# Decoder layer on one core: mask and scores as one entry of TensorE's order, MLP weights last in the first transfers, a new order of all tiles

### What does this kernel compute?

```python
x = x + self_attention(layernorm(x))            # 16 heads of 16, causal mask, softmax, output projection
x = x + cross_attention(layernorm(x), ctx, mask)  # biases, scores clipped at +-50, softmax, output
                                                # projection, times a scale, then layernorm, gamma, beta
x = x + bitlinear(silu(a) * b, w_down)          # a, b = split(bitlinear(layernorm(x), w_gate_up))
# bitlinear(x, w): w / mean(|w|) rounded to -1, 0, 1; rows of x rounded to 8-bit whole numbers by
# their own largest value; product, then scaled back. w_gate_up is 2048 x 256, w_down 256 x 1024.
```

### What was edited?

All 16 tiles get a new order on all engines, and with it new banks and a new set of waits. On TensorE the three entries `do_mask(n)`, `do_scores0(n)` and `do_scores1(n)` become one. The loads of x for tiles 2 to 5 are issued ahead of the MLP weights (before: tiles 2 and 3 ahead of them, 4 and 5 behind), and the context of tile 2 moves to ScalarE's queue. GpSimd writes the ones of the value tiles before the causal mask. Two small buffers (`bvT`, `bv_sides`) lie inside `hr(0)`. The body of the operations stays as it was.

```diff
-            def do_mask(n):
-                masks(SC_A[n])
-
-            def do_scores0(n):
+            def do_scores(n):
                 pe.wait_ge(sems["kbd0_ready"], n + 1)
...
-                scores(SC_A[n], qT(n), kbd(n), 0, False)
-
-            def do_scores1(n):
-                scores(SC_A[n], qT(n), kbd(n), 1, False)\
-                    .then_inc(sems["scores1_done"], 1)
+                [masks(SC_A[n]), scores(SC_A[n], qT(n), kbd(n), 0, False), scores(SC_A[n], qT(n), kbd(n), 1, False)][-1]\
+                    .then_inc(sems["scores_done"], 1)
...
             load("wo1", w_sb["wo1"], wo1)
+            load_x(2)
             load("wq2", w_sb["wq2"], wq2)
-            load_x(2)
-            load_x(3)
+            for n in (3, 4, 5):
+                load_x(n)
             load("wgu", wgu_f, wgu)
             load("wdn", wdn_f, wdn)
-            sp.dma_start(ctx_sb(2)[:], ctxT[2]).then_inc(ctx_loaded[2], 16)
...
             load("wo2", wo2)
-            act.dma_start(ctx_sb(1)[:], ctxT[1]).then_inc(ctx_loaded[1], 16)
+            for n in (1, 2):
+                act.dma_start(ctx_sb(n)[:], ctxT[n]).then_inc(ctx_loaded[n], 16)
```

The start of TensorE's list, after the 64 matmuls of `hold_clock`, which stay:

```diff
-            do_k2(0); do_xn_t_A(0); do_v2(0); do_q1(0); do_v1(0); do_k1(0); pe.wait_ge(sems["v2_b_ready"], 1)
-            do_xn_t_A(1); do_mask(0); pe.wait_ge(sems["v1_11_ready"], 1); do_v2(1); do_scores0(0); do_q1(1)
-            do_scores1(0); pe.wait_ge(sems["v2_b_ready"], 2); do_v1(1); do_xn_t_A(2); do_k1(1)
...
+            do_xn_t_A(0); do_q1(0); do_v1(0); do_k1(0); do_xn_t_A(1); do_k2(0); pe.wait_ge(sems["v1_01_ready"], 1)
+            do_v2(0); do_scores(0); pe.wait_ge(sems["v2_b_ready"], 1); do_q1(1); do_v1(1)
+            pe.wait_ge(sems["kT1_ready"], 1); do_xn_t_A(2); do_k1(1); pe.wait_ge(sems["sub1_done"], 1); do_k2(1)
+            do_p_t_0(0); do_p_t_1(0); do_v2(1); do_pvA(0); pe.wait_ge(sems["v1_00_ready"], 2); do_scores(1)
...
```

Before, stage B's scores of tile 0 (`do_stB(0)`) come behind stage A's scores of tile 11, and the first MLP matmuls (`do_up1(0)`) follow stage B's scores of tile 3. After the change `do_stB(0)` comes behind stage A's scores of tile 3, and `do_up0(0)` behind those of tile 7. The end of TensorE's list:

```diff
-            do_o_t_B(14); pe.wait_ge(sems["h1_done"], 13); do_h_t(11); do_yB(14); do_o_t_B(15); do_down(11)
-            do_yB(15); pe.wait_ge(sems["fin_ready"], 12); do_xq_t(13); do_up0(13)
-            pe.wait_ge(sems["yD_ready"], 16); do_up1(13); do_h_t(12)
-            hold_clock(17, 6)
-            do_down(12)
-            hold_clock(41, 6)
-            do_xq_t(14); do_up0(14); do_up1(14); do_xq_t(15)
-            hold_clock(26, 6)
-            pe.wait_ge(sems["h0_done"], 15); do_up0(15); pe.wait_ge(sems["h1_done"], 15); do_up1(15); do_h_t(13)
-            hold_clock(17, 6)
-            do_down(13)
-            hold_clock(11, 6)
-            pe.wait_ge(sems["h1_done"], 16); do_h_t(14)
...
+            pe.wait_ge(sems["fin_ready"], 12); do_up0(13); do_pvB(15); do_h_t(12); do_o_t_B(15); do_down(12)
+            do_yB(15)
+            hold_clock(40, 7)
+            do_xq_t(14); do_h_t(13); do_up1(14); do_up0(14); do_down(13); do_xq_t(15); do_up1(15)
+            pe.wait_ge(sems["h0_done"], 15); do_up0(15)
+            hold_clock(73, 7)
+            pe.wait_ge(sems["h0_done"], 16); do_h_t(14)
             hold_clock(15, 7)
             do_down(14); do_h_t(15)
             hold_clock(15, 7)
```

More of the change, by code:

```diff
@@ L42, in score_set @@
     return tuple(first + step * k for k in range(PC))
[L47 to L60, removed]
@@ L67 @@
[L67 to L71, removed]
+XT_A = (0, 2, 3, 5, 2, 6, 6, 5, 2, 5, 0, 5, 6, 6, 7, 4)
+QK_1 = (0, 1, 7, 2, 2, 6, 6, 7, 5, 4, 0, 5, 3, 4, 1, 5)
+V_1 = (1, 2, 4, 7, 4, 7, 5, 2, 7, 0, 5, 7, 2, 2, 1, 7)
+SC_A = tuple(score_set(*k) for k in ((4, 1), (0, 1), (3, 1), (3, 1), (2, 1), (1, 1), (0, 1), (3, 1), (0, 1), (4, 1), (0, 1), (1, 1), (3, 1), (3, 1), (0, 1), (1, 1)))
+PT_0 = (5, 1, 2, 0, 7, 7, 7, 7, 0, 7, 0, 0, 2, 0, 6, 6)
@@ new lines @@
+PT_1 = (6, 0, 1, 3, 0, 6, 0, 2, 1, 6, 6, 5, 4, 0, 5, 7)
+PV_A = (6, 1, 7, 0, 6, 1, 0, 7, 0, 7, 0, 2, 6, 0, 6, 5)
+OT_A = (6, 1, 7, 0, 0, 1, 0, 0, 0, 4, 0, 2, 6, 2, 6, 5)
+Y_A = (6, 7, 7, 0, 6, 4, 0, 7, 6, 6, 5, 2, 5, 2, 6, 5)
+XT_B = (0, 0, 1, 0, 7, 6, 0, 6, 0, 5, 0, 2, 0, 7, 0, 7)
+Q_2 = (0, 1, 0, 1, 7, 1, 7, 6, 0, 5, 5, 2, 0, 0, 0, 7)
+K_2 = (3, 4, 2, 7, 5, 1, 1, 3, 1, 1, 7, 1, 2, 5, 6, 2)
+V_2 = (1, 7, 3, 6, 7, 6, 7, 6, 3, 7, 1, 0, 0, 7, 0, 5)
+SC_B = tuple(score_set(*k) for k in ((3, 1), (4, 1), (2, 1), (1, 1), (0, 1), (3, 1), (0, 1), (0, 1), (1, 1), (1, 1), (3, 1), (0, 1), (3, 1), (1, 1), (0, 1), (4, 1)))
@@ new lines @@
+PV_B = (1, 1, 0, 6, 5, 7, 5, 1, 0, 0, 1, 6, 5, 0, 4, 4)
+OT_B = (1, 1, 7, 6, 5, 0, 0, 1, 0, 5, 1, 6, 5, 0, 4, 4)
+Y_B = (1, 1, 1, 1, 0, 0, 0, 2, 5, 5, 3, 0, 5, 0, 4, 4)
+XQT = (7, 4, 7, 7, 4, 5, 0, 7, 5, 2, 5, 6, 4, 2, 4, 2)
+UP_0 = ((2, 1), (1, 2), (2, 3), (3, 2), (7, 4), (2, 3), (5, 6), (3, 0), (7, 5), (2, 7), (0, 7), (6, 7), (0, 1), (3, 1), (3, 0), (0, 3))
+UP_1 = ((3, 4), (4, 6), (4, 5), (4, 5), (1, 2), (7, 6), (7, 1), (7, 2), (0, 1), (3, 4), (1, 2), (0, 1), (5, 6), (2, 0), (4, 1), (2, 6))
@@ L74, in decoder_layer @@
+H_T = (4, 6, 6, 6, 1, 1, 7, 7, 7, 7, 5, 3, 5, 5, 0, 3)
+DOWN = (4, 6, 4, 6, 6, 7, 7, 7, 7, 5, 5, 3, 5, 5, 0, 3)
+W_SUM = 1
+BV_T = 7
+BV_Y = 7
 def decoder_layer(nc, xs, ctxT, mask, wq1, wk1, wv1, wo1, wq2, wk2, wv2, wo2, vectors, wgu, wdn,
@@ L132, in decoder_layer @@
         fin = ring("fin", [P, C])
-        bvT, bv_sides = sb("bvT", [P, CC, P]), sb("bv_sides", [P, 2, P])
+        bvT, bv_sides = (hr(0)[:, k * C:(k + 1) * C].rearrange("p (c t) -> p c t", c=CC) for k in range(2))
         psum = ctx.enter_context(nc.psum_tensor("psum", [P, 8 * BANK], F32))
@@ L259, in _, with causal_mask, first_ones @@
             pool.wait_ge(s_const, 1)
-            def mask_and_first_ones():
-                for z in (causal_q, vA(0), vA(1)):
-                    pool.memset(z[:], 0.0).then_inc(s_pchain, 1)
+            def causal_mask():
+                step(pool.memset(causal_q[:], 0.0))
+                for b in range(NB):
+                    v = causal_q[b * S:(b + 1) * S, :].rearrange("q (h k) -> q h k", k=S)
+                    ins = pool.affine_select(out=v, in_=v, compare_op=ALU.is_ge, fill=-BIG, base=0,
+                                             pattern=[[0, 2 * P // S], [-1, S]], channel_multiplier=1)
+                    if b == 0:
+                        step(ins)
+                ins.then_inc(s_causal, 1)
+                pool.wait_ge(s_causal, 1)
+            def first_ones():
+                for n in range(2):
+                    pool.memset(vA(n)[:], 0.0).then_inc(s_pchain, 1)
                     done[0] += 1
                 pool.wait_ge(s_pchain, done[0])
[L266 to L269, removed]
                 for n in range(2):
@@ L332, in do_rstdC @@
                     .then_inc(sems["rstdC"], 1)
-            mask_and_first_ones()
+            first_ones()
+            causal_mask()
             do_vepsA(0); do_rstdA(0)
@@ new lines, in _ @@
+            do_rstdA(9); do_clip(3); do_vepsD(2); do_rstdD(2); do_vepsB(4); do_rstdB(4); do_x1b(4); do_vepsD(3)
+            do_rstdD(3); do_vepsA(10); do_rstdA(10); do_vepsC(2); do_rstdC(2); do_clip(4); do_vepsB(5)
+            do_rstdB(5); do_vepsA(11); do_rstdA(11); do_vepsD(4); do_rstdD(4); do_clip(5); do_vepsB(6)
+            do_rstdB(6); do_vepsD(5); do_vepsA(12); do_rstdA(12); do_vepsB(7); do_rstdB(7); do_clip(6)
+            do_vepsA(13); do_rstdA(13); do_x1b(5); do_rstdD(5); do_vepsD(6); do_vepsC(3); do_rstdC(3); do_clip(7)
@@ new lines, in _ @@
+            do_vepsD(10); do_rstdD(10); do_vepsC(9); do_rstdC(9); do_clip(11); do_vepsB(12); do_rstdB(12)
+            do_vepsD(11); do_x1b(12); do_rstdD(11); do_vepsC(10); do_rstdC(10); do_clip(12); do_vepsC(11)
+            do_rstdC(11); do_vepsD(12); do_rstdD(12); do_x1b(13); do_vepsB(13); do_rstdB(13); do_vepsC(12)
+            do_rstdC(12); do_clip(13); do_x1b(14); do_vepsB(14); do_rstdB(14); do_vepsD(13); do_rstdD(13)
+            do_vepsC(13); do_rstdC(13); do_clip(14); do_x1b(15); do_vepsB(15); do_rstdB(15); do_vepsD(14)
@@ L359, in _ @@
+            do_rstdD(14); do_clip(15); do_vepsC(14); do_rstdC(14); do_vepsD(15); do_rstdD(15); do_vepsC(15)
+            do_rstdC(15)
         @block.scalar
@@ L388, in do_qT @@
                 act.wait_ge(sems["k1_done"], n + 1)
-                act.activation(qT(n)[:], bank(QK_1[n])[:, 0:C].rearrange("p (c b q) -> p c b q", c=CC, b=NB), ACT.Copy)\
-                    .then_inc(sems["qT_ready"], 1)
+                act.activation(qT(n)[:], bank(QK_1[n])[:, 0:C].rearrange("p (c b q) -> p c b q", c=CC, b=NB), ACT.Copy)
             def do_kbd0(n):
@@ L415, in do_v1_10 @@
                 act.wait_ge(sems["v1_done"], n + 1)
-                act.activation(vA(n)[0 * S:1 * S, 1, :, 0 * D:1 * D], value_half(n, 1, 0), ACT.Copy)
+                act.activation(vA(n)[0 * S:1 * S, 1, :, 0 * D:1 * D], value_half(n, 1, 0), ACT.Copy)\
+                    .then_inc(sems["v1_10_ready"], 1)
             def do_v1_11(n):
@@ L467, in do_qbd10 @@
                 act.activation(qbd(n)[:, 1, :, 0, :], bank(Q_2[n])[:, 1 * P:2 * P].rearrange("p (b q) -> p b q", b=NB),
```

(126 more changed lines are left out.)

510 lines of the change are left out of this document (177 added, 333 removed).

### Where does the old version spend its time?

How to read it: one execution, slowest core, us unless ns; L and a number is a source line. 1 busy time by engine, 2 the same in 40 slices (tenths; PEclk the granted TensorE clock), 3 DMA queues, 4 the chain that set the end, 5 groups by cost and what they waited for, 6 DMA issues and landing times.

```text
span 305.7 us, 9493 instructions
## 1 busy us (share of the span) xinstructions
PE 286.7 (94%) x3813; PEld 230.2 (75%) x3832; DVE 241.6 (79%) x696; ACT 215.3 (70%) x469; POOL 91.5 (30%) x187
## 2 busy tenths in 40 slices
PE   6779999999999999999999999999999999979885
PEld 6657889778787788786878877878877768746664
DVE  2419999864665427969899789998999999999992
ACT  2517689677678787768857868879687687866364
POOL 7302033310201025710561323334454242453100
PEclk9979999999999999999999999999999999999999
DMA  7970010100000000100110000101001010000001
GB/s 231 416 283 2 1 39 10 29 19 6 32 2 2 3 19 18 36 2 19 36 38 19 18 2 19 38 22 32 19 20 36 17 38 3 18 19 19 17 3 51
DMA packets 8683, 12.67 MB, mean 41 GB/s; under 512 B 1088, under 2 KB 7232, under 8 KB 8384
## 3 DMA queue, kind: packets, MB, share of 16 engines
q1 hardware_dynamic: 7488, 10.23, 9.8%
q10 hardware_dynamic: 1152, 1.85, 1.6%
HBM read 9.97 MB, written 2.10 MB: 39 GB/s over the span
## 4 chain that ended last, share of the span: by engine, by line
PE 73%; DVE 8%; ACT 7%; DMA 5%; issue 3%; SPq 2%; POOL 1%; DVEq 0%; ACTq 0%
PE psum L616 22%; PE psum L622 15%; PE psum L628 12%; PE psum L644 6%; PE psum L669 6%; PE psum L653 5%; PE psum L661 5%; DMA xin<-in_xs 5%; ACT hr L534 2%; PE psum L635 2%; ACT hT L539 1%; SPq L198 1%; ACT expB L507 1%; ACT th L524 1%; DVE negmax L1052 1%
## 5 line engine op out<-in xcount | busy, mean ns | idle before, releaser
L1052 DVE TENSOR_REDUCE negmax<-psum 128x16 f32<-128x1024 f32 x16 | 19.5, 1219 | 17.7 <-PE psum L644 17.7
L669 PE MATMUL psum<-wgu_q,xqT 128*128 128x512 bf16 x109 | 28.3, 379 | 3.7 <-ACT xqT L518 1.9
L311 POOL TENSOR_SCALAR probB<-expB,hi_all 128x1024 f32<-128x1024 f32 x16 | 18.0, 1122 | 33.8 <-ACT expB L507 33.8
L669 PEld LDWEIGHTS psum<-wgu_q,xqT 128*128 128x128 bf16 x128 | 11.6, 98 | 12.3 <-ACT xqT L518 1.9
L534 ACT ACTIVATE hr<-hh,codedc,hsc 128x1024 f32<-128x1024 f32 x16 | 19.8, 1235 | 1.5 <-DVE hsc L1247 1.3
L306 POOL TENSOR_TENSOR x1b<-x,vectors_sb 128x256 f32<-128x256 f32 x16 | 11.7, 732 | 28.9 <-DVE x L1139 18.8
L661 PEld LDWEIGHTS psum<-vB,probB 128*64 128x64 f32 x512 | 16.2, 138 | 5.0 <-issue 2.0
L628 PE MATMUL psum<-ident,probA 128*128 128x128 f32 x128 | 19.6, 281 | 0.0
L661 PE MATMUL psum<-vB,probB 128*64 128x34 f32 x512 | 18.0, 225 | 1.5 <-POOL probB L311 1.5
L507 ACT ACTIVATE expB<-psum 128x1024 f32<-128x1024 f32 x16 | 16.4, 1027 | 4.0 <-PE psum L644 3.9
L316 POOL TENSOR_SCALAR vepsD<-mvD 128x1 f32<-128x1 f32 x16 | 5.8, 360 | 43.4 <-DVE mvD L1126 43.4
(11 more groups left out here) (153 smaller groups left out, 826.6 us busy)
## 6 DMA issues: line engine op xcount, KB each, us to landing
xin<-in_xs SPq DMA_DIRECT2D x16, 128.0 KB, 2.1
wgu_f<-in_wgu SPq DMA_DIRECT2D x1, 2048.0 KB, 14.1
out<-fin SPq DMA_DIRECT2D x16, 128.0 KB, 1.7
ctx_sb<-in_ctxT SPq DMA_DIRECT2D x14, 128.0 KB, 2.1
wdn_f<-in_wdn SPq DMA_DIRECT2D x1, 1024.0 KB, 15.9
vectors_sb<-in_vectors ACTq DMA_DIRECT2D x1, 514.5 KB, 8.1
wv<-in_wv ACTq DMA_DIRECT2D x2, 256.0 KB, 5.2
wk<-in_wk SPq DMA_DIRECT2D x2, 256.0 KB, 4.9
```

The costliest lines, as they stand in the source:

```text
L311: pool.tensor_scalar(probB(n)[:], expB(n)[:], hi_all[:, n:n + 1], E_LO, ALU.min, ALU.max)\
L669: last = pe.matmul(bank(k), x[:, c, :], wgu_q[:, c, f0:f0 + HALF], start=(c == 0), stop=(c == CC - 1))
L1052: dve.tensor_reduce(negmax(n)[:].rearrange("p (r m) -> p r m", r=PC), score_rows(SC_A[n]), AX.X, ALU.max, negate=True)\
```

### How long did it take before?

| what | value |
|---|---|
| median of 3 runs | 309.13 us (307.77 to 309.27) |
| the profiled execution's own time | 307.53 us |
| its span | 305.7 us |
| TensorE busy | 286.7 us (94%) |
| VectorE busy | 241.6 us (79%) |
| ScalarE busy | 215.3 us (70%) |
| GpSimd busy | 91.5 us (30%) |
| DMA, all queues | 12.67 MB |
| chain that ended last | TensorE 73%, VectorE 8%, ScalarE 7%, DMA 5% |

### What was predicted before the run?

TensorE, busy 94%, was taken to bound most of the span, with VectorE full in the tail. 309.1 less 3.0 (head) less 1.0 (tail) plus 0.4 (middle) gave 305.5 us, range 300.5 to 310.5 us.

### What happened to the run time?

Change in run time: -3.0%.

| what | before | after |
|---|---|---|
| median | 309.20 us (307.77 to 311.73) | 299.68 us (299.40 to 301.75), 4 runs each |
| ratio | 1 | 0.9698, 95% interval 0.9621 to 0.9774 |
| the profiled execution's own time | 307.53 us | 299.68 us |
| its span | 305.7 us | 297.9 us |
| TensorE busy | 286.7 us (94%) | 282.1 us (95%) |

The kernel became 3.0% faster, 9.5 us by the medians and 7.8 us by the spans of the two profiled executions.

A forecast was written before the change was run, and what follows sets the result against it.

The forecast's parts named there:

- The losses named in the head: Head: TensorE waits 1.89 us for a context tile, 1.74 us for the third normalised tile; low clock costs 1.3 us.
- I give back 2 us: Head: weight sums wait for a later landing and the first score chain has little beside it; 3.0 us net gain.
- A second term: Head: 5.0 us of TensorE waits and low clock counted as open to win, 3.0 us of it as gained.
- The context tile's wait: Head: TensorE's 1.89 us wait for a context tile, open to win with the second context tile read later.
- The middle: Middle: almost no idle time to win; merging mask and scores takes away some freedom, 0.4 us lost.
- The tail: Tail: earlier cross attention and MLP leave two tiles' MLP, not three, after the last output projection; 1 us gained.
- The strongest way to a slower kernel: From the third tile: one late item holds TensorE in each of 16 tiles, 5.6 us, ending at 311.1; slower: 0.19.

### Why was the prediction wrong in size?

It forecast 305.5 us and a faster kernel; the direction was right and the time, 299.68 us, fell below the range. The main cause of the outcome is the head. In the kernel before, VectorE idled 7.83 us for one x tile issued behind 3 MB of MLP weights, and a context tile on the other queue landed late beside these weights. TensorE lost waits and clock by it. With only the x loads of tiles 4 and 5 moved ahead of the weights, the kernel before took 302.16 us instead of 309.95 us, 7.8 us (2.5%) of the 3.0% that the whole change gave.

- The losses named in the head, 5.0 us in all (1.89 us for a context tile, 1.74 us for the third normalised tile, 1.3 us at a low clock), were the right ones. At 32 us the kernel after had about 5.8 us more of TensorE's work behind it, an estimate good to about 1 us.
- "I give back 2 us", for weight sums that wait for a later landing and a thin first score chain, is the step that failed. Almost nothing was given back. The first weight sum began at 20.92 us after a wait of 0.28 us, VectorE's output for the transposes at 24.83 us came in time, and TensorE was busy 7.99 and 7.77 us of the two 8 us stretches from 16 us on. What the new start costs is one wait of 0.56 us at 9.05 us.
- A second term was mis-sized: the sum took the head's loss from one execution, and that one, at 307.53 us, was the fastest on record of the kernel before. The four executions beside the kernel after had a median of 309.20 us, so the medians differ by 9.5 us where the spans of the two profiled executions differ by 7.8 us. The part of the loss that changes from run to run was not in the sum. In fourteen further executions of the kernel before the mean granted clock was 0.982 to 0.994 and the time 308.06 to 311.18 us; with the x loads first it was 1.000 in all four and the time 301.76 to 302.43 us. The clock is not all of it: at the same 0.994 the kernel before took 307.53 to 309.68 us. Nor is the kernel after free of it: one of its four executions, at 0.994, took 301.75 us. What else varies stays open.
- The context tile's wait was to go because the entry was moved back, and that works: in the kernel after with the x loads put back, the tile lands at 16.2 us and is read at 19.10 us without a wait. But the wait goes even with the entry in place: with only the x loads moved, that load landed 8.6 us after its issue instead of 11.1 us, as the 2 MB weight load on the other queue started 1 us later. Moving the context load ahead as well gave 301.63 us, no more than the repeats spread.
- The middle was put at 0.4 us lost. The lead in work is 5.8 us at 32 us and 6.6 us at 240 us, which is less of a change than that estimate resolves, so whether the middle lost or gained is not shown. Its blocks did get cheaper: a whole score block takes 0.62 to 0.68 us where two halves took 0.41 us each, and the score matmuls fell from 12.55 to 10.87 us in all. The Trainium skill, "TensorEngine Tiling (Array Packing)", section "Key Properties", says that changing the tiling mode drains TensorE. Fewer changes for the same matmuls fit it, though no run here isolates the drain.
- Merging is no gain by itself, however. Added to the kernel before with its x loads first, it gave 301.33 against 302.16 us, ratios 0.9751 and 0.9748: the 2.3 us saved in the blocks came back mostly as 1.9 us more of waits. In the new order, with the second half of the scores put back behind one more entry, the kernel took 316.01 us.
- The tail was put at 1 us gained, and that was right. From the last output projection of cross attention to the end it is 26.8 us before and 22.2 us after, with 3.6 us less of TensorE's work in it, which leaves 1.0 us. This was read from the traces; no run changed the tail alone.
- The strongest way to a slower kernel, one late item in each tile of a fixed order, did not come about in this order. The kernel after with the score entry cut in two shows that it is real: the second half's delay by one entry in each of 16 tiles, with the dearer blocks that come with it, cost 16.3 us, 1 us a tile.

What stays open is where the rest of the last 2.5 us, from 302.16 to 299.68 us, comes from. By the spans it is 2.1 us (300.0 and 297.9 us), of which the tail has about 1.0 us; how the other 1.1 us divide between the cheaper blocks and the order is not shown. The ratios 0.9748 and 0.9698 have overlapping intervals.

### What carries over to other kernels?

Where engines follow fixed lists, a load that nothing urgent needs can stand in front of everything urgent: look for the longest idle time of each engine in the head, see which load ended it, and see what stood before that load in its queue. Put small tiles ahead of large weights in the queue: here that alone gave a lead of 5.0 us at 32 us. Moving the first reader of the late tile behind the work that is ready helps too, but less here, 2.4 us, as the wait came back a few entries later. Price a head that lets TensorE idle by several executions, since time and clock differ between them.
